# A layer of gated recurrent attention and mixture FFN: two copies of the gate stage's buffers, and one joined GEMM in the output projection

## The edit

Three things are changed. The scratch buffers of the gate stage, `sgs`, `obs` and `otb`, exist twice, and chunk c uses copy c % 2; each has a token of its own for when it is free. The squares ahead of the passes alternate between the two `obs` as well. In the output projection, the two GEMMs of a chunk (512 columns each, one after the other, each over all 16 slices of the contraction) become one that goes over the slices once and does both column blocks at each; the additions that read the two banks then both wait for the end of that GEMM.

```diff
--- before.py
+++ after.py
@@ -1061,11 +1061,12 @@
             ofm = AR.alloc("ofm", [128, VDC * TH], BF16)
             gsc2 = [AR.alloc("gsc", [128, GV], F32) for _ in range(2)]
             gsc2_free = [None, None]
-            sgs = AR.alloc("sgs", [128, GV], F32)
-            obs = AR.alloc("obs", [128, GV], F32)
-            otb = AR.alloc("otb", [128, GV], BF16)
-            otb_free = None
-            sgs_free = [None]
+            sgs2 = [AR.alloc("sgs", [128, GV], F32) for _ in range(2)]
+            obs2 = [AR.alloc("obs", [128, GV], F32) for _ in range(2)]
+            otb2 = [AR.alloc("otb", [128, GV], BF16) for _ in range(2)]
+            otb_free2 = [None, None]
+            sgs_free2 = [None, None]
+            obs_free2 = [None, None]
             msq = AR.alloc("msq", [128, NHC * HH], F32)
             ofm_tok = [None] * NHC
             wg_pre[1] = load_w("wgb2", wg, D, VD, col0=GV, ncols=GV)
@@ -1075,16 +1076,18 @@
                     wo_pre[0] = load_w("wob2", wo, VD, D, col0=0, ncols=D2)
                 wgb2, twg2 = wg_pre[vh]
                 sq = None
-                obs_free = None
                 for c in range(NHC):
-                    sq = sop(lambda s, c=c, vh=vh: s.activation(
+                    obs = obs2[c % 2]
+                    sq = sop(lambda s, c=c, vh=vh, obs=obs: s.activation(
                         obs.ap(0, 128, 0, GV),
                         ov_ap(c, vh * GV, GV), AF.Square,
                         bias=0.0, scale=1.0),
-                        waits=bPAT + [obs_free] + obs.birth)
-                    obs_free = vop(lambda v, c=c: v.tensor_reduce(
-                        msq.ap(0, 128, c * HH, HH),
-                        obs.ap3(0, 128, 0, [[DV, HH], [1, DV]]), AX.X, ALU.add),
+                        waits=bPAT + [obs_free2[c % 2]] + obs.birth)
+                    obs_free2[c % 2] = vop(
+                        lambda v, c=c, obs=obs: v.tensor_reduce(
+                            msq.ap(0, 128, c * HH, HH),
+                            obs.ap3(0, 128, 0, [[DV, HH], [1, DV]]),
+                            AX.X, ALU.add),
                         waits=[sq] + msq.birth)
                 si = sop(lambda s: s.activation(msq.ap(0, 128, 0, NHC * HH),
                                                 msq.ap(0, 128, 0, NHC * HH),
@@ -1128,29 +1131,35 @@
 
                 def g_gate(c, vh):
                     gsc = gsc2[c % 2]
+                    sgs = sgs2[c % 2]
+                    obs = obs2[c % 2]
+                    otb = otb2[c % 2]
                     sg = None
                     for g in range((GV + 511) // 512):
                         cn = min(512, GV - g * 512)
-                        sg = sop(lambda s, g=g, cn=cn: s.activation(
+                        sg = sop(lambda s, g=g, cn=cn, sgs=sgs, gsc=gsc:
+                                 s.activation(
                             sgs.ap(0, 128, g * 512, cn),
                             gsc.ap(0, 128, g * 512, cn),
                             AF.Silu, bias=0.0, scale=1.0),
-                            waits=[gv_tok[c][g], sgs_free[0]] + sgs.birth)
+                            waits=[gv_tok[c][g], sgs_free2[c % 2]] + sgs.birth)
                     gsc2_free[c % 2] = sg
-                    gop(lambda g, c=c, vh=vh: g.tensor_tensor(
+                    gop(lambda g, c=c, vh=vh, obs=obs: g.tensor_tensor(
                         obs.ap(0, 128, 0, GV),
                         ov_ap(c, vh * GV, GV),
                         msq.ap3(0, 128, c * HH, [[1, HH], [0, DV]]),
-                        ALU.mult), waits=[iv, sgs_free[0]] + obs.birth)
-                    o2 = gop(lambda g: g.tensor_tensor(
+                        ALU.mult), waits=[iv, obs_free2[c % 2]] + obs.birth)
+                    o2 = gop(lambda g, obs=obs: g.tensor_tensor(
                         obs.ap(0, 128, 0, GV), obs.ap(0, 128, 0, GV),
                         gnw_sb.ap3(0, 128, 0, [[0, HH], [1, DV]]),
                         ALU.mult), waits=[t_gnw])
-                    o3 = vop(lambda v: v.tensor_tensor(
+                    o3 = vop(lambda v, obs=obs, sgs=sgs, otb=otb:
+                             v.tensor_tensor(
                         otb.ap(0, 128, 0, GV), obs.ap(0, 128, 0, GV),
                         sgs.ap(0, 128, 0, GV), ALU.mult),
-                        waits=[sg, o2, otb_free] + otb.birth)
-                    sgs_free[0] = o3
+                        waits=[sg, o2, otb_free2[c % 2]] + otb.birth)
+                    sgs_free2[c % 2] = o3
+                    obs_free2[c % 2] = o3
                     for j0 in range(0, HH, 4):
                         nj = min(4, HH - j0)
                         bnk = TBK[j0 // 4 % 2]
@@ -1177,14 +1186,15 @@
                     if c < NHC:
                         g_proj(c)
                     if c - 1 >= 0:
-                        otb_free = g_gate(c - 1, vh)
+                        otb_free2[(c - 1) % 2] = g_gate(c - 1, vh)
                     if c < NHC:
                         g_evac(c)
                 bPAT = phase_barrier()
                 AR.freebuf(wgb2, toks=bPAT)
                 AR.freebuf(ovhh[vh], toks=bPAT)
 
-            for b in (msq, otb, obs, sgs, gsc2[0], gsc2[1]):
+            for b in (msq, otb2[0], otb2[1], obs2[0], obs2[1], sgs2[0],
+                      sgs2[1], gsc2[0], gsc2[1]):
                 AR.freebuf(b, toks=bPAT)
             AR.freebuf(xmf, toks=bPAT)
 
@@ -1200,15 +1210,10 @@
                 wob2, two2 = wo_pre[dh]
                 for c in range(NHC):
                     bk = [FB[0], FB[1]] if c % 2 == 0 else [FB[2], FB[3]]
-                    mW_b = []
-                    for b in range((D2 + 511) // 512):
-                        cn = min(512, D2 - b * 512)
-                        mW_b.append(gemm(
-                            lambda j, c=c: ofm.ap(0, 128, j * TH + c * 128, 128),
-                            lambda j, g, b=b, cn=cn: wob2.ap(
-                                0, 128, j * D2 + b * 512, cn),
-                            VDC, [bk[b]], cn,
-                            waits=[ofm_tok[c]] if b == 0 else (), ktok=two2))
+                    mW = gemm(lambda j, c=c: ofm.ap(0, 128, j * TH + c * 128, 128),
+                              lambda j, g: wob2.ap(0, 128, j * D2 + g * 512,
+                                                   min(512, D2 - g * 512)),
+                              VDC, bk, D2, waits=[ofm_tok[c]], ktok=two2)
                     sb = c % 2
                     rst = strip_load(x_main, tok0 + c * 128, sb)
                     xa = None
@@ -1219,8 +1224,7 @@
                                      x1bufs.ap(0, 128, c * D + dh * D2 + g * 512, cn),
                                      bk[g][0:128, 0:cn],
                                      strips[sb].ap(0, 128, dh * D2 + g * 512, cn),
-                                     ALU.add),
-                                 waits=[mW_b[g], rst] + x1bufs.birth)
+                                     ALU.add), waits=[mW, rst] + x1bufs.birth)
                     for g in range((D2 + 511) // 512):
                         bset(bk[g], xa)
                     strip_free[sb] = xa
```

## What the kernel has to compute

```python
def _L0_attn_ref(hidden_states, Wq, Wk, Wv, Wg, Ws, Wo, g_norm_weight):
    q = to_heads(hidden_states @ Wq, DK)
    k = to_heads(hidden_states @ Wk, DK)
    v = to_heads(hidden_states @ Wv, DV)
    s = jnp.clip(to_heads(hidden_states @ Ws, M), CLAMP_MIN, CLAMP_MAX)
    o = jnp.transpose(_chunk_abc(q, k, v, s), (0, 2, 1, 3))
    g = (hidden_states @ Wg).reshape(b, t, H, DV)
    o = o * jax.lax.rsqrt(jnp.mean(jnp.square(o), axis=-1, keepdims=True) + EPS) * g_norm_weight
    o = o * (g * jax.nn.sigmoid(g))
    return o.reshape(b, t, VALUE_DIM) @ Wo
...
x = _layernorm(x + _L0_attn_ref(x, ...), axis=-1)
x = _layernorm(x + _L0_ffn_ref(x, ...), axis=-1)
```

## Where the time went without the edit

| what | value |
| --- | --- |
| median of 2 runs | 1907.19 us (1906.37 to 1908.01) |
| the profiled execution's own time | 1912.04 us |
| its span, slowest core (core 0) | 1910.5 us |
| spans of the 8 cores | 1896.0 to 1910.5 us |
| granted TensorE clock, mean of a core | 0.772 to 0.784 |
| busy: TensorE matmul, VectorE, ScalarE, GpSimd | 1300.7, 532.5, 411.9, 229.2 us |
| chain that ended last: PE, DMA, DVE, ACT, issue, POOL | 47%, 19%, 14%, 8%, 7%, 4% |

### One profiled run, no edit

One profiled execution on the slowest core, in us unless ns is written; L12 is line 12 of the kernel. 1 busy time (PEld: TensorE's weight loads), 2 busy tenths in 40 slices (PEclk: granted clock), 3 DMA queues, 4 the chain that ended last, 5 costly groups with the idle time before them and its releaser, 6 DMA issues.

```text
span 1910.5 us, 18710 instructions; the slowest of 8 cores (1896.0 to 1910.5 us)
## 1 busy us (share of the span) xinstructions
PE 1300.7 (68%) x6704; PEld 644.7 (34%) x6800; DVE 532.5 (28%) x886; ACT 411.9 (22%) x568; POOL 229.2 (12%) x220
## 2 busy tenths in 40 slices
PE   3458889968995554687585658968555567668562
PEld 1124444434443333333242323424333333334231
DVE  2013333232002222344421362000222234352135
ACT  0000000001124444321200131102444432120013
POOL 2100000000002111342100001100111134110000
PEclk9669999979995555789787868979555578878786
DMA  9950100014205000567965249961400055894502
GB/s 180 179 87 22 45 23 23 23 44 85 48 1 88 0 1 1 84 94 154 210 99 88 39 80 229 164 105 17 72 1 1 1 89 89 177 166 77 88 1 88
DMA packets 61515, 146.25 MB, mean 77 GB/s; under 512 B 7536, under 2 KB 12016, under 8 KB 56048
## 3 DMA queue, kind: packets, MB, share of 16 engines
q0 software_dynamic: 54800, 102.90, 35.2%
q1 hardware_dynamic: 5472, 33.76, 5.5%
q10 hardware_dynamic: 1152, 8.39, 1.2%
HBM read 237.45 MB, written 8.39 MB: 129 GB/s over the span
## 4 chain that ended last, share of the span: by engine, by line
PE 47%; DMA 19%; DVE 14%; ACT 8%; issue 7%; POOL 4%; DVEq 1%; ACTq 0%; POOLq 0%; another core or an unknown queue 0%
PE fb L245 45%; DMA wvb<-wv 6%; DMA wob<-wo 4%; DMA wkb<-wk 3%; DMA w1b<-w 3%; PE tb L245 2%; POOL wbf L265 2%; ACT rbuf L265 1%; DMA wsb<-ws 1%; DVE x1bufs L265 1%; DVE msq L265 1%; DVE st L265 1%; DVE sm L265 1%; ACT wrw L265 1%; ACT cfm L265 1%
## 5 line engine op out<-in xcount | busy, mean ns | idle before, releaser
L245 PE MATMUL fb<-w1b,x2fm 128*128 128x512 bf16 x496 | 126.3, 413 | 39.0 <-DMA w1b<-w 37.6
L245 PE MATMUL fb<-wvb,xpf 128*128 128x512 bf16 x503 | 118.2, 393 | 32.0 <-DMA wvb<-wv 31.6
L245 PE MATMUL fb<-wob,ofm 128*128 128x512 bf16 x500 | 117.9, 396 | 24.6 <-DMA wob<-wo 23.5
L245 PE MATMUL fb<-wvb,xmf 128*128 128x512 bf16 x501 | 117.5, 394 | 17.6 <-DMA wvb<-wv 16.9
L245 PE MATMUL fb<-wgb,xmf 128*128 128x512 bf16 x500 | 126.0, 414 | 1.5 <-issue 1.1
L265 DVE TENSOR_TENSOR okb<-fb,rbuf 128x256 f32<-128x256 f32 x32 | 13.6, 425 | 311.4 <-ACT rbuf L265 168.4
L245 PE MATMUL fb<-wsb,xpf 128*128 128x512 bf16 x249 | 68.8, 437 | 34.0 <-DMA wsb<-ws 19.7
L245 PEld LDWEIGHTS fb<-w1b,x2fm 128*128 128x128 bf16 x512 | 51.9, 104 | 107.2 <-issue 58.6
L245 PEld LDWEIGHTS fb<-wvb,xpf 128*128 128x128 bf16 x512 | 50.5, 100 | 96.9 <-issue 42.1
L265 DVE TENSOR_TENSOR s1f<-s1f,fb 64x256 f32<-64x256 f32 (+1 forms) x48 | 24.1, 502 | 209.0 <-PE fb L245 207.3
L245 PEld LDWEIGHTS fb<-wob,ofm 128*128 128x128 bf16 x512 | 51.5, 101 | 90.6 <-issue 35.8
(11 more groups left out here) (149 smaller groups left out, 1879.5 us busy)
## 6 DMA issues: line engine op xcount, KB each, us to landing
strip<-x_main SPq DMA_DIRECT2D x24, 1024.0 KB, 10.0
wvb<-wv POOLq DMA_DIRECT2D x16, 1024.0 KB, 36.1
wgb<-wg POOLq DMA_DIRECT2D x16, 1024.0 KB, 20.4
wob<-wo POOLq DMA_DIRECT2D x16, 1024.0 KB, 23.1
w1b<-w POOLq DMA_DIRECT2D x16, 1024.0 KB, 22.7
strip<-x_pre SPq DMA_DIRECT2D x8, 1024.0 KB, 7.5
wqb<-wq POOLq DMA_DIRECT2D x8, 1024.0 KB, 31.1
y<-x1bufs ACTq DMA_DIRECT2D x8, 1024.0 KB, 5.0
```

What stands on the lines that cost most here:

```text
L245: t.matmul(o, l, r, start=a, stop=b, is_transpose=(True if tpp else None)))
```

## Expected

TensorE's waits for the first `otb` of each gate pass and for Wo's last piece were taken as the bound. Gate stage 18.6 us plus output projection 3.6, together 22, of which 19 were taken off: 1888 us, range 1878 to 1902.

## On the chip

The kernel now needs 1.1% less time.

The changed kernel's time has the ratio 0.9893 to the kernel before, 95% interval 0.9864 to 0.9923. So the change is worth 1.1%, about 20 us by the ratio and 18 us by the medians.

A forecast was written before the change was run, and what follows sets the result against it.

The forecast's parts named there:

- The forecast's mechanism: Gate stage: with two buffers VectorE's sums, not the square-sum chain of 2.6 us, set the period; 3.75 us less a pass.
- The first pass gains all of it.: Gate stage, first pass in each half: TensorE's 9.34 us wait for the first `otb` shrinks by the full 3.75 us.
- The second pass: Gate stage, second pass: the 3.07 us wait for the first `otb` goes, and the next 32 matmuls take 2.5 us less.
- The 3 us taken off: Whole kernel: the terms came to 22 us together, but only 19 us were taken off its time, with no reason given.
- The joined GEMM: Output projection: 12 fewer matmuls behind Wo's last piece, 2.6 us less; later addition 0.8 us more; net 3.6 in two halves.
- The strongest counter-argument: Loads, not their start, set when Wo and W1 arrive; gate gain waited away, 1.6 us lost to additions: 1909 us.

## Review

### Why the prediction was right

The forecast was 1888 us with a range of 1878 to 1902; the measured median is 1890.73 us, and the ratio of 0.9893 stands for about 20 us less. The forecast was a sum: 3.75 us for the first pass of the gate stage, 5.6 for the second and 1.8 for the output projection, all this in two halves, 22 us, of which 3 were taken off. The gate stage's buffers gave most of the gain, as forecast: with the output projection left as it was, they alone brought the ratio to 0.992. Two sizes inside the gate stage were wrong and partly cancelled.

**The main cause: the squares alternate between two buffers.** Ahead of each pass of the gate stage, ScalarE squares and VectorE sums four chunks. On one buffer the two took turns, with a period of 2.6 us; on two the four sums take 5.19 us together and end 3.8 us sooner after the first began. TensorE stands waiting for what hangs on those sums, and the second load of Wo starts only when the stage ends. With the rest of the change in place, putting the squares back on one buffer lengthened the gate stages by 20.0 us (171.5 against 151.5 in two halves) and moved the ratio from 0.9893 to 1.0002. The forecast's mechanism and its figure for the sums, 3.75 us a pass, held: with the squares on two buffers the transposes of the first `otb` came 3.8 us sooner after the first sum, both when GpSimd worked beside the multiplication into `otb` (15.2 against 19.0 us) and when it didn't (13.4 against 17.3).

**The step that was mis-sized: "The first pass gains all of it."** It gained 2.9 us in the first half and 1.9 in the second, and up to the first transposes 2.1 in both. The forecast gave the second copies of the chunk buffers no cost. The copies let GpSimd start on the next chunk at the very moment at which VectorE forms the first `otb`. Then the first `otb` of every pass took 2.95 us and not 1.23, 1.7 us longer, and TensorE waited for it. When GpSimd was made to wait for that multiplication, with the buffers where they were, all 16 took 1.22 to 1.23 us again and the transposes came 1.7 us sooner; TensorE's wait in the first pass fell from 7.40 to 5.58 us (second half: 6.86 to 4.12). The two gate stages together became 6.2 us shorter, 145.3 against 151.5. That it was the addresses of the new buffers is ruled out, since they didn't change. The ratio moved from 0.9893 to 0.9876, about 3 us, the expected way, but within the intervals. So only the traces measure the overlap's price; in whole times it isn't shown.

**The second pass: nearly the right sum, from other terms.** The forecast was 3.07 us of waiting gone and 2.5 us for matmuls that run on at the quick rate, 5.6 together; the pass became 5.0 and 5.2 us shorter. Up to the first transposes it gained 2.1 us in the first half (2.7 in the second), and behind them 2.9 (2.5), since not only the 31 matmuls but the transposes too ran at the quick rate. The first part fell short for the same reason as in the first pass: with GpSimd held back it was 3.8 and 4.4 us. That is more than the 3.07 us of the forecast, which took the wait for the most that could be gained; but the projections ahead of the wait ended sooner as well on this core (62 matmuls in 14.47 us and not 16.09), so the whole 3.8 us of the sums came through.

**The 3 us taken off: luck.** The forecast gave no reason for them. The gate stages gained 15.0 us and not 18.6. With GpSimd held back they gained 21.2, which is 2.6 more than the forecast's 18.6, nearly all of it in the second passes; the overlap then cost 6.2. The 3.6 us between 18.6 and 15.0 are about what was taken off.

**The joined GEMM: right in its stretch, not shown in the whole time.** The forecast was 2.6 us gained from 12 fewer matmuls behind the last piece of Wo, 0.8 us lost to the addition that no longer overlaps, net 1.8 us in a half, 3.6 in two. Six kernels were traced: the two of the case and four variants; four of the six have the joined GEMM. From the last piece to the last chunk's reduction the four took 52.4, 53.8, 52.7 and 52.9 us in two halves on their slowest cores, the two without it 56.7 and 57.6: on average 4.2 us less. Over all cores the means are 53.2 and 56.8, 3.6 less. Whether the loads of Wo take some of it back can't be told: in two halves that wait differs by 5 to 6 us between the cores of one kernel. In whole times the joined GEMM alone can't be told from nothing: ratio 0.9998 (0.9972 to 1.0023).

**The strongest counter-argument was false.** It said that the loads, and not their start, set when Wo is there, so that the gate stage's gain would be waited away. The chain that ended last has this load in the first half, before:

```profile
874.16 39.57 DMA wob<-wo
```

and after:

```profile
867.28 40.16 DMA wob<-wo
```

It begins 5.3 us after the last transposes of the gate stage in both (868.90 and 862.01 us) and takes about as long. From the end of the gate stage to the last piece of Wo it took 45.0 and 45.2 us before, 45.6 and 44.9 after, and 45.4 to 46.2 in the variants. Over all cores and both halves the mean was 88.2 us before, 88.7 after and 89.5 with GpSimd held back, with gate stages of 166.9, 151.9 and 145.9 us. So by these means about 1 us of the 15 or 21 that the stage saved was waited away.

### What to carry to other kernels

When one wait ends on a short chain between two engines (square, sum, square, sum), a second buffer for that chain can be worth far more than second buffers in the loop behind it: here 20 us in the gate stages against a loss of 5 to 6. Before a buffer is doubled to let an engine run ahead, look at what its instructions will then run beside. If it is GpSimd, and VectorE forms a product of two SBUF operands on the critical path, hold GpSimd back until that product is done; here that took 6.2 us off the gate stages in the trace, and its gain in the whole time, about 3 us, is not clear of the noise. Where weights arrive in pieces, put the loop over the pieces outermost, so that least work is left behind the last piece; here it left 104 matmuls of 116, and that gain too shows only in the traces.

### What the hardware showed that was not expected

VectorE's product of two SBUF operands and GpSimd's products don't run side by side. In the trace of the changed kernel a GpSimd product begins at 798.34 us and ends at 800.24; VectorE's product begins at 798.37 and ends at 801.32, 1.08 us after GpSimd. At 805.70 GpSimd begins and ends at 808.05; VectorE's product ends at 809.13, again 1.08 us after it. It works the other way round as well: the product of GpSimd that begins at 800.38, under VectorE's, took 3.14 us instead of 2.35. The Trainium skill, "SBUF — State Buffer", section "Who interferes with whom", says that a VectorE instruction with two SBUF inputs contends with a GpSimd instruction that reads SBUF. Its section "Summary: rules for kernel authors" adds that the second one to issue is fully blocked until the first is done. These rows agree: 2.95 and 3.35 us are the rest of GpSimd's instruction and then 1.08 us. VectorE's copies out of PSUM beside a GpSimd product (793.77 and 793.81) were not slowed: 1.49 us for two, the same as at 819.36 with no GpSimd product beside them, and GpSimd's 1.89.

The granted TensorE clock of the second gate pass of the first half was 0.85 before (0.84 or 0.85 on all cores) and 0.90 after the change (0.87 to 0.91). With GpSimd held back it was 0.96 on the slowest core, by the view of windows:

```profile
824.42:861.21 36.79, 30.69 (x157) 14.84 (x161) 19.07 (x25) 12.06 (x15) 20.04 (x12) 0.96 0.75 115
```

and 0.91 on six of the other seven. About the same number of matmuls (157 and 158 recorded) took 30.69 us there, and 35.26 before. Part of this is what followed TensorE's wait for the first `otb`. In the kernel before, the clock fell during the wait of 3.07 us (0.87 on average), and over the 31 matmuls behind it, 9.65 us, it was 0.73 on average, partly 2.4 GHz and partly 1.2. In the changed kernel it stayed at 1.00, 2.4 GHz, through the wait of 1.40 us and the 7.07 us of the matmuls behind it. The other part is the first 62 matmuls of the pass, which follow a wait of 5.15 or 5.16 us in all three kernels (before, the change, the change with GpSimd held back). On the slowest cores they took 16.09, 15.68 and 14.47 us. The last figure is not that kernel's own: another of its cores took 16.12 us for the same 62. When the clock rises after such a wait differs between cores of one execution, and why stays open.
